# Sampling loops of a deformable convolution: where the slot waits stand, and in how many steps a tap is taken

**Profiler page.** How to read it: one execution, slowest core, us unless ns; L and a number is a source line. 1 busy time by engine, 2 the same in 40 slices (tenths; PEclk the granted TensorE clock), 3 DMA queues, 4 the chain that set the end, 5 groups by cost and what they waited for, 6 DMA issues and landing times.

```text
span 1187.5 us, 25164 instructions
## 1 busy us (share of the span) xinstructions
PE 1030.9 (87%) x5436; PEld 392.9 (33%) x5437; DVE 913.0 (77%) x1641; ACT 399.0 (34%) x540; POOL 156.5 (13%) x131
## 2 busy tenths in 40 slices
PE   4997784599999999999844999999999999999974
PEld 3445663133223223233231332323232332223253
DVE  4657638688888878888776888878887898788762
ACT  3532322812412451411037305441435015621031
POOL 6100000001202121101000002111121011301100
PEclk9998877599999999999965999999999999999986
DMA  7900001101201220201111002310121102401201
GB/s 144 348 2 2 1 1 36 41 20 39 60 0 40 57 62 20 57 3 40 39 36 41 20 20 69 87 40 20 37 62 40 40 20 72 105 1 39 60 1 36
DMA packets 37586, 55.16 MB, mean 46 GB/s; under 512 B 16971, under 2 KB 18323, under 8 KB 37396
## 3 DMA queue, kind: packets, MB, share of 16 engines
q1 hardware_dynamic: 35268, 42.28, 15.2%
q0 software_dynamic: 2256, 12.17, 3.0%
HBM read 41.02 MB, written 13.39 MB: 46 GB/s over the span
## 4 chain that ended last, share of the span: by engine, by line
PE 58%; DVEq 14%; DVE 14%; issue 10%; ACT 2%; DMA 1%; POOL 0%; POOLq 0%; ACTq 0%
PE psA L1139 14%; PE psW L1152 13%; PE T L1152 12%; PE psA L739 6%; DVE arena L1461 4%; DVEq L392 4%; PE psA L1130 3%; DVEq L435 2%; DVEq L1461 2%; DVE arena L1481 2%; DVE arena L1328 2%; PE psA L693 2%; DVEq L1481 1%; PE psA L680 1%; DMA arena<-in_convw 1%
## 5 line engine op out<-in xcount | busy, mean ns | idle before, releaser
L1481 DVE TENSOR_TENSOR arena<-arena,psA 128x512 f32 x600 | 378.0, 683 | 35.9 <-issue 10.8
L1461 DVE TENSOR_TENSOR arena<-arena 128x512 f32 x516 | 324.1, 689 | 94.6 <-PE psA L1139 50.9
L1139 PE MATMUL psA<-arena,cst 64*64 64x512 f32 x2064 | 347.8, 613 | 24.0 <-DVE arena L1461 21.9
L1215 ACT ACTIVATE arena<-arena,cst 128x576 f32<-128x576 f32 (+2 forms) x236 | 167.1, 765 | 557.4 <-DVE arena L1461 513.8
L597 POOL TENSOR_TENSOR arena<-arena (+1 forms) x96 | 133.4, 1416 | 935.9 <-PEq L1145 935.9
L1152 PE MATMUL psW<-arena,cst 128*64 128x512 f32 x632 | 214.7, 618 | 3.8 <-DVE arena L1481 3.8
L1139 PEld LDWEIGHTS psA<-arena,cst 64*64 64x64 f32 x2064 | 118.6, 133 | 243.9 <-issue 237.2
L1152 PE MATMUL T<-arena,cst 128*64 128x512 f32 x568 | 190.7, 617 | 3.2 <-DVE arena L1481 3.0
L1220 ACT ACTIVATE arena<-arena 128x1152 f32<-128x1152 f32 (+1 forms) x94 | 132.4, 1409 | 5.9
L1152 PEld LDWEIGHTS psW<-arena,cst 128*64 128x64 f32 x632 | 60.3, 134 | 156.4 <-DVE arena L1481 155.1
L1152 PEld LDWEIGHTS T<-arena,cst 128*64 128x64 f32 x568 | 54.2, 134 | 138.4 <-DVE arena L1481 137.2
(11 more groups left out here) (219 smaller groups left out, 548.7 us busy)
## 6 DMA issues: line engine op xcount, KB each, us to landing
arena<-planes SPq DMA_DIRECT2D x124, 284.0 KB, 4.0
planes<-arena POOLq DMA_DIRECT2D x1, 10000.0 KB, 29.2
planes<-arena SPq DMA_DIRECT2D x4, 512.0 KB, 5.3
arena<-in_convw POOLq DMA_DIRECT2D x4, 472.0 KB, 9.1
X<-in_x SPq DMA_DIRECT2D x8, 128.0 KB, 10.6
out_x<-X SPq DMA_DIRECT2D x16, 64.0 KB, 1.8
cst<-in_consts SPq DMA_DIRECT2D x1, 528.0 KB, 5.0
arena<-in_w SPq DMA_DIRECT2D x8, 64.0 KB
```

Of the source, the lines that this page charges most:

```text
L1139: mm = pe.matmul(psA[64 * h:64 * h + 64, at:at + BANK], ident[rows, rows], Pt[rows, i, h], start=False, stop=True, skip_group_check=True, ...
L1215: act.activation(dst[:, i], src, ACT.Abs, bias=const("shift")[:, bass.ds(at + i, 1)]).then_inc(hat_abs, 1)
L1461: dve.tensor_tensor(Pt[:, i, h].rearrange("p (s y) -> p s y", s=SPAN), along_y, along_x.broadcast_to([128, SPAN, HW]), ALU.mult).then_inc( ...
L1481: dve.tensor_tensor(Mt[:, i, h].rearrange("p (y c) -> p y c", c=CG), v.rearrange("p (y c) -> p y c", c=CG), w.rearrange("p (y c) -> p y c" ...
```

**Old kernel.**

- median of 3 runs: 1188.39 us (1188.22 to 1190.1)
- the profiled execution: 1189.38 us, its span 1187.5 us
- busy over the span: PE 87%, PE weight loads 33%, DVE 77%, ACT 34%, POOL 13%
- mean granted clock of PE: 0.93 of full speed

**Reference program.**

```
value  = t @ Wv + bv                       # 4 groups of 8 channels
om     = t @ Wom + bom                     # per pixel, group and tap: offset x, offset y, mask; 9 taps
loc    = pixel + tap + offset
out    = sum over taps of mask * bilinear(value, loc)      # zero outside the image
t      = out @ Wo                          # then batch norm
```

**Patch.**

- In both loops each product carries its own wait for its own slot (`wait_op` against a register), so that the wait stands in the product, behind the arithmetic of its addresses. `taps` becomes `slots`, counted up by one after each product, and `steps` is counted up by one likewise; both start at 1.
- The held slots of an iteration are gone. The list's low four bits are taken into `first` by one register instruction, the next four into `second` by another, and the products' addresses are worked out from these.
- The word of the unit to come is loaded into one register `coming` in `weights`; `weigh` takes list and pair count from it. Row count and first row are taken once per unit, at the head of `weigh`. The load that stood in each iteration of the column's last `weigh(0)` stands once behind that loop.
- The first column's mask products come first: three of the four stand ahead of the wait for the words and the loads of the first two units.

```diff
--- before.py
+++ after.py
@@ -1411,22 +1411,36 @@
             dve.scalar_tensor_tensor(out=unit_words, in0=first, scalar=1048576.0, in1=unit_taps, op0=ALU.mult,
                                      op1=ALU.add).then_inc(d_cols, 1)
 
-            def fetch_list(b):
-
-                word = dve.snap(regs[f"word{b}"], min_val=0, max_val=(1 << 23) - 1)
-                dve.reg_load(regs[f"list{b}"], tap_lut[0:1, bass.ds(word & 511, 1)])
-                tap_pairs(dve, word, regs[f"pairs{b}"])
-
-            dve.wait_ge(d_words, 16 * (l + 1))
-            for b in range(2):
-                unit_word(dve, regs, UNIT * b, f"word{b}")
-                fetch_list(b)
-            dve.reg_mov(regs["here"], 0)
-            first_group = group_counts(dve, 0)
+            def held_in(name, top, low=0):
+                return dve.snap(regs[name], min_val=low, max_val=top)
+
+            def fetch_list(b, word):
+
+                dve.reg_alu(regs["taken"], regs[word], 511, op=ALU.bitwise_and)
+                dve.reg_load(regs[f"list{b}"], tap_lut[0:1, bass.ds(held_in("taken", 511), 1)])
+
+            def count_pairs(b):
+
+                dve.reg_alu(regs["taken"], regs[f"word{b}"], 12, op=ALU.logical_shift_right)
+                dve.reg_alu(regs[f"pairs{b}"], regs["taken"], 15, op=ALU.bitwise_and)
+
+            def first_tap(b):
+                dve.reg_alu(regs["first"], regs[f"list{b}"], 15, op=ALU.bitwise_and)
+
+            def second_tap(b):
+                dve.reg_alu(regs["second"], regs[f"list{b}"], 240, op=ALU.bitwise_and)
 
             masks = OM.rearrange("p j y -> p (j y)")[:, 2 * G * TAPS:2 * G * TAPS + TAPS]
             to = dve.snap(regs["rows_at"], min_val=0, max_val=HY)
             for k in range(4):
+                if k == 3:
+                    dve.wait_ge(d_words, 16 * (l + 1))
+                    for b in range(2):
+                        unit_word(dve, regs, UNIT * b, f"word{b}")
+                        fetch_list(b, f"word{b}")
+                        count_pairs(b)
+                    dve.reg_mov(regs["here"], 0)
+                    first_group = group_counts(dve, 0)
                 h = hy[:, bass.ds(to + k * (HY // 4), HY // 4)].rearrange("p (s t) -> p s t", s=2)[:, :, HW:HW + TAPS]
...
-            def take_next(b):
-                dve.reg_mov(regs[f"word{b}"], dve.snap(regs[f"next{b}"]))
-
-            def rows_of_unit(b):
-                word = dve.snap(regs[f"word{b}"], min_val=0, max_val=(1 << 23) - 1)
-                row_pairs(dve, word, regs["bound"])
-                hold(dve, word >> 20, 0, SPAN - 2, reg=regs["step"])
-
-            def weights(b, rows_at, beside):
-
+            def weights(b, rows_at, beside=None, at=None):
+
+                first_tap(b)
                 dve.reg_add(regs["hats"], regs["hats"], 1)
                 dve.wait_ge(ax_ready, dve.snap(regs["hats"]))
                 dve.sem_inc(dve_turn, 1)
-                with dve.Fori(0, dve.snap(regs[f"pairs{b}"], min_val=1, max_val=5)):
-                    w = dve.snap(regs[f"list{b}"], min_val=0, max_val=(1 << 31) - 1)
-                    slots = (hold(dve, (w & 15) * HW, 0, (K - 1) * HW, reg=regs["slot0"]),
-                             hold(dve, (w >> 4 & 15) * HW, 0, K * HW, reg=regs["slot1"]))
+                with dve.Fori(0, held_in(f"pairs{b}", 5, 1)):
                     for i, h in itertools.product(range(2), range(2)):
-                        along_y = hys[i][:, bass.ds(rows_at, HY)].rearrange("p (s t) -> p s t", s=SPAN)[:, :, bass.ds(slots[i], HW)]
-                        along_x = axs[i][:, b, h:h + 1, bass.ds(slots[i], HW)]
                         if h == 0:
-                            dve.wait_ge(w_sum, dve.snap(regs["taps"]) + (2 * i + 2))
+                            slot = held_in("second", 16 * K) * (HW // 16) if i else held_in("first", K - 1) * HW
+                        along_y = hys[i][:, bass.ds(rows_at, HY)].rearrange("p (s t) -> p s t", s=SPAN)[:, :, bass.ds(slot, HW)]
+                        along_x = axs[i][:, b, h:h + 1, bass.ds(slot, HW)]
                         dve.tensor_tensor(Pt[:, i, h].rearrange("p (s y) -> p s y", s=SPAN), along_y,
-                                          along_x.broadcast_to([128, SPAN, HW]), ALU.mult).then_inc(p_ready, 1)
-                        if (i, h) == (0, 1):
+                                          along_x.broadcast_to([128, SPAN, HW]), ALU.mult)\
+                            .wait_op(w_sum, regs["slots"], "sem-ge").then_inc(p_ready, 1)
+                        if (i, h) == (0, 0):
+                            second_tap(b)
+                        elif (i, h) == (0, 1) and beside:
                             beside()
+                        elif (i, h) == (0, 1):
+                            unit_word(dve, regs, at, "coming")
                         elif (i, h) == (1, 0):
-                            rows_of_unit(1 - b)
-                    dve.reg_mov(regs[f"list{b}"], w >> 8)
-                    dve.reg_add(regs["taps"], regs["taps"], 4)
-
-            def weigh(b, beside=None):
-
-                take_next(b)
+                            dve.reg_alu(regs[f"list{b}"], regs[f"list{b}"], 8, op=ALU.logical_shift_right)
+                            first_tap(b)
+                        dve.reg_add(regs["slots"], regs["slots"], 1)
+
+            def weigh(b):
+
+                dve.reg_alu(regs["taken"], regs[f"word{b}"], 16, op=ALU.logical_shift_right)
+                dve.reg_alu(regs["bound"], regs["taken"], 15, op=ALU.bitwise_and)
+                dve.reg_alu(regs["step"], regs[f"word{b}"], 20, op=ALU.logical_shift_right)
                 dve.wait_ge(v_loaded[b], dve.snap(regs["loads"]) + (32 - 16 * b))
                 dve.reg_add(regs["loads"], regs["loads"], 16)
-                with dve.Fori(0, dve.snap(regs["bound"], min_val=1, max_val=SPAN // 2)):
-                    s = dve.snap(regs["step"], min_val=0, max_val=SPAN - 2)
+                with dve.Fori(0, held_in("bound", SPAN // 2, 1)):
+                    s = held_in("step", SPAN - 2)
                     for i, h in itertools.product(range(2), range(2)):
                         w = psA[:, bass.ds((s + i) * HW + (1024 * b + BANK * h), HW)]
                         v = Vt[:, b, h, bass.ds((s + i) * CG, HW * CG)]
-                        dve.wait_ge(acc_sum, dve.snap(regs["steps"]) + (2 * i + h + 1))
                         dve.tensor_tensor(Mt[:, i, h].rearrange("p (y c) -> p y c", c=CG), v.rearrange("p (y c) -> p y c", c=CG),
-                                          w.rearrange("p (y c) -> p y c", c=1).broadcast_to([128, HW, CG]), ALU.mult).then_inc(m_ready, 1)
+                                          w.rearrange("p (y c) -> p y c", c=1).broadcast_to([128, HW, CG]), ALU.mult)\
+                            .wait_op(acc_sum, regs["steps"], "sem-ge").then_inc(m_ready, 1)
                         if (i, h) == (0, 1):
-                            fetch_list(b)
-                        elif (i, h) == (1, 0) and beside:
-                            beside()
-                    dve.reg_add(regs["steps"], regs["steps"], 4)
+                            fetch_list(b, "coming")
+                        elif (i, h) == (1, 0):
+                            dve.reg_mov(regs[f"word{b}"], regs["coming"])
+                            count_pairs(b)
+                        dve.reg_add(regs["steps"], regs["steps"], 1)
                     dve.reg_add(regs["step"], regs["step"], 2)
 
-            def word_at(at, b):
-                return lambda: unit_word(dve, regs, at, f"next{b}")
+            def next_at():
+                return dve.snap(regs["at"], min_val=0, max_val=NWORD - 1)
 
...
@@ -1505,16 +1517,16 @@
                     weights(0, rows_at, columns)
                     after = dve.snap(regs["after"], min_val=0, max_val=G * MAX_SPANS)
                     with dve.Fori(1, m):
-                        weights(1, rows_at, word_at(dve.snap(regs["at"], min_val=0, max_val=NWORD - 1), 0))
+                        weights(1, rows_at, at=next_at())
+                        weigh(0)
                         dve.reg_add(regs["at"], regs["at"], UNIT)
-                        weigh(0)
-                        weights(0, rows_at, word_at(dve.snap(regs["at"], min_val=0, max_val=NWORD - 1), 1))
+                        weights(0, rows_at, at=next_at())
+                        weigh(1)
                         dve.reg_add(regs["at"], regs["at"], UNIT)
-                        weigh(1)
-                    weights(1, rows_at, word_at(after, 0))
-                    weigh(0, word_at(after + UNIT, 1))
-                    rows_of_unit(1)
-                    dve.wait_ge(w_sum, dve.snap(regs["taps"]) + LEAD)
+                    weights(1, rows_at, at=after)
+                    weigh(0)
+                    unit_word(dve, regs, after + UNIT, "coming")
+                    dve.wait_ge(w_sum, dve.snap(regs["slots"]) + (LEAD - 1))
                     dve.sem_inc(dve_turn, 1)
```

(8 more changed lines are left out.)

**Effect.** Run time went down by 8.7%.

The changed kernel takes 1085.37 us (median of 4 runs, 1083.0 to 1087.07) against 1189.22 (4 runs, 1188.22 to 1190.1) for the kernel before on the same chip: ratio 0.9126, 95% interval 0.9105 to 0.9146. The forecast was 1101 with a range of 1084 to 1140. The profiled execution took 1087.07 us, its span 1085.2: 102.3 us less than the span before.

What follows compares the result with a forecast made beforehand. The vector engine's sequencer was taken to bound the loop over taps. Gains of 29 + 6 + 7 + 5.5 + 5 + 26 + 9 = 87.5 us took 1189.38 to 1102, median 1101; range 1084 to 1140, own range 1090 to 1118.

Steps and rivals of the forecast that it cites:

- The bound: Loop over taps: the vector engine's sequencer needs 2.94 us per iteration, falling to 2.14, under the engine's 2.42.
- Iterations over taps: Gaps in `weights`: 29 us from 50 further iterations, 6 from 13 several-pair units behind `weigh`, 5 from 12 unit borders.
- The fifth product: In `weights` behind `weigh`: it must wait for the matrix engine's clears and first sum, so only 0.47 us can go.
- Entries to `weights`: First products behind `weigh`: 21 one-pair units gain 0.33 us each, 7 us; 10 column starts gain 0.55 each, 5.5 us.
- `weigh`, 26: Loop over rows: gaps at tap 1's place and 0.38 us in some 33 iterations vanish, 26 us gained.
- the extra load: Load in each iteration of a column's last `weigh(0)`: 0.38 us in some 33 iterations, 12.5 us of the 26.
- The wait inside a product: Products of both loops: a met wait needn't break their overlap, taken as nothing; bounds 0.08 us gain, 0.1 loss per product.
- Masks first: Start of each layer: three masks pass in idle time, first product 4.4 us earlier, twice, 9 us.
- GpSimd: Masks for the next columns: cost taken as nothing; if late, each of 12 columns would lose what it lacks.
- Rival 1: Both loops: the matrix engine becomes the bound, 34 us lost, 1135 us; chance 0.17.
- Rivals 2 and 3: Products with waits: each costs 0.1 us, 1146 at most, chance 0.08; or none overlaps the one ahead, 1229, chance 0.04.
- Rival 4: Both loops: the sequencer stops at each waiting product and never gets ahead, 1154 us; chance 0.05.

Runs made afterwards that it cites:

- The clears' edit: Matrix engine's clears of a unit's sums in one pass of bf16 zeros instead of two of fp32: kernel before 1192.44 us, changed kernel 1073.65 us.
- Each half alone: Kernel before with only the waits moved into the products, 1143.98 us; changed kernel with the waits put back ahead of the address steps, 1131.65 us.
- short_clears: Changed kernel with the matrix engine's clears of a unit's sums in one pass of bf16 zeros instead of two of fp32: 1073.65 us, ratio 0.9019.
- split_masks: short_clears with each of GpSimd's mask multiplications cut into two halves of 288 elements: 1074.02 us, ratio 0.9021.

**Why the prediction was right, and where its terms were not.**

The measured 1085.37 is inside the range, but 1.4 us above its lower end and below the 1090 to 1118 that the forecast gave itself; the gain of 103.9 us is 19% more than the 87.5. The mechanism holds, and the sizes of its terms held less well:

- **The bound.** Right: before, the sequencer set the pace. The clears' edit gives 1.2 us in the loops before and 13.1 after.
- **Iterations over taps, 29 + 6 + 5 = 40.** Measured 36.6. Eight extra steps of some 0.07 us push the sequencer past the engine and four don't, as 2.14 us of work against 2.42 says. But with eight, 2.14 + 0.56 = 2.70 us would be due for a steady iteration, and most take 2.53: the working put the sequencer's part about 0.2 us too high.
- **The fifth product.** Forecast 3.7 us behind the last product of `weigh` through the matrix engine's clears. That product began at 247.37 - 0.60 = 246.77, so it is 250.49 - 246.77 = 3.72, and short clears remove the wait.
- **Entries to `weights`, 7 + 5.5 = 12.5.** Measured 22.0 at 44 places, 0.50 each. The sum had 31 of them at 0.40, and the other 13 within the 6 us of the term above, so the two terms together are the fairer measure: forecast 52.5, measured 58.6. Each half alone gives little at the entries (6.7 by the waits, 8.8 by the steps, from 43.3), so here both had to go.
- **`weigh`, 26.** The term furthest off. What it counted, gaps between the products of an iteration, gave 28.2, nearly all ahead of third and fourth products. What it left out, the first products of a `weigh` and of its iterations, gave another 18.5. The 12.5 us that it put to the extra load are where it said: before, the 35 iterations with a second load lose 11.9 us between their products. But the load needn't have gone for that: with only the waits moved these 35 lose 5.6, and with the load put back into the change they lose nothing between their products, while the first products of all iterations lose 3.8 more.
- **The wait inside a product, taken at nothing.** Right: groups of four still take 2.50 us. The rule of the Trainium skill weighed there (Perfetto Trace Analysis, section DVE / Act Engine Instruction), that the sequencer goes past such a product, fails in this trace: the product at 250.489, which waited, is followed by the next sequencer step at 250.502, 13 ns after its start, with none in the 0.6 us of waiting. It is 13 to 29 ns at all 36 products of this trace ahead of which the engine was idle and the sequencer had nothing left to do. The gain comes from the steps ahead of the product, done before the wait instead of after.
- **Masks first, 9.** Measured 9.1 in the change. (The terms for the first product add up to 222.85 and not 222.95; it came at 223.78, 1.0 of this because line 1411 ended later.)
- **GpSimd, counted as free unless late.** It was late at four column starts, where 0.55 us each were forecast as a gain and 2.0 were lost in all. And it was in the way, which no term had: 7.3 us ahead of second products.
- **The last stage, not in the sum.** 4.6 us of loss, by the granted clock.

Together 98.7 + 9.1 - 4.6 - 1.0 = 102.2 for a measured 102.3 in the span; the forecast was 87.5. The main error was to leave out the first products of `weigh`. Part of it was offset by losses that nobody foresaw, 7.3 us by GpSimd and 4.6 by the clock; without these the time would have been below the range, so that it came inside owes something to luck.

Rival 1 came true in part: the matrix engine now has 80% of the chain, but it holds products back mostly at the turn from `weigh` to `weights`, and steady iterations keep the vector engine's 2.41 us. Rivals 2 and 3 are out, as products start 0.60 apart and not 0.7. Rival 4 had one half right: the sequencer does stop at a product that waits. But it gets far enough ahead wherever the wait is met, so the time of 1154 didn't follow.

**What to carry to other kernels.**

Where a sequencer sets the pace, put the wait into the instruction that needs it, and its address steps ahead; but count the sequencer's steps too, since here either alone gave half. Add up the gaps by place in the loop, over all places, before a gap is priced from the one that stands out. When an engine becomes faster, look at which instructions now overlap another engine's on the same memory, and read small edits from the stretch that they touch, not from the total.

**What the runs showed of the hardware.**

- A vector product with both inputs in SBUF that begins during a GpSimd multiplication of 1.4 us lasts beyond its end (1.75 to 1.89 us for 0.69). A GpSimd multiplication that begins during such a product is lengthened in turn (1.84 to 1.90 us for 1.42 in `short_clears`, 1.24 to 1.30 for 0.80 in `split_masks`), so that cutting it in halves makes the two engines alternate and saves nothing.
- The vector engine's sequencer doesn't go past a product that waits for its semaphore (next step 13 to 29 ns behind its start, 36 cases), and a wait that is met doesn't break the overlap of products (0.60 us apart).
- The same last stage takes 68.2 to 70.2 us at a granted clock of 0.79 to 0.81, and 72.5 to 73.3 at 0.75 or 0.76.
